# Scores eight steps ahead instead of nine, maxima transposed two steps ahead instead of three, in an attention kernel on eight cores

**Profile.** The page is one execution under the profiler, slowest core; times in us unless marked ns, Lnnn a source line. Parts: engine busy times, 40 slices in busy tenths (PEclk is TensorE's granted clock), DMA queues, the critical chain, the costliest instruction groups (busy, mean ns, idle before and its releaser), DMA issues.

```text
span 120.9 us, 2425 instructions; the slowest of 8 cores (119.5 to 120.9 us)
## 1 busy us (share of the span) xinstructions
PE 113.2 (94%) x870; PEld 38.9 (32%) x870; DVE 93.8 (78%) x115; ACT 88.2 (73%) x185; POOL 42.0 (35%) x117
## 2 busy tenths in 40 slices
PE   6999899999999999998999999899999989999940
PEld 2254535523222232222322223322322232332530
DVE  6328953999999999998999999899899890350350
ACT  4032553353899999998899999889999888883451
POOL 1081799989620933310302112031030221006030
PEclk9999999999999999999999999999999999999997
DMA  3860144833865665942006006003200000000202
GB/s 89 216 234 0 43 98 109 220 57 116 157 168 148 213 179 119 238 110 76 7 5 170 14 5 167 14 5 104 75 5 11 3 5 5 1 5 0 87 0 87
DMA packets 10156, 10.18 MB, mean 84 GB/s; under 512 B 2300, under 2 KB 7712, under 8 KB 10144
## 3 DMA queue, kind: packets, MB, share of 16 engines
q1 hardware_dynamic: 9552, 9.46, 29.9%
q0 software_dynamic: 256, 0.26, 0.9%
q10 hardware_dynamic: 336, 0.30, 0.8%
HBM read 4.25 MB, written 4.72 MB: 74 GB/s over the span
## 4 chain that ended last, share of the span: by engine, by line
PE 83%; ACT 8%; DVE 5%; issue 1%; POOLq 1%; POOL 0%
PE banks L526 21%; PE banks L486 16%; PE banks L506 10%; PE banks L560 6%; PE banks L536 6%; ACT probs L750 5%; PE banks L603 4%; PE banks L619 4%; PE banks L614 3%; DVE neg_max L882 3%; PE banks L599 2%; PE banks L543 2%; PE banks L607 2%; PE banks L640 2%; PE banks L551 1%; PE banks L634 1%
## 5 line engine op out<-in xcount | busy, mean ns | idle before, releaser
L882 DVE TENSOR_REDUCE neg_max<-banks 128x2 f32<-128x1024 f32 x64 | 74.5, 1220 | 2.4 <-PE banks L506 2.2
L750 ACT ACTIVATE probs<-banks 128x512 f32<-128x512 f32 x128 | 68.4, 597 | 6.1 <-PE banks L486 4.1
L486 PE MATMUL banks<-qk_slot 64*128 64x512 bf16 x128 | 38.3, 382 | 1.3 <-ACT probs L750 1.3
L506 PE MATMUL banks<-qk_slot 64*128 64x512 bf16 x128 | 35.6, 382 | 0.3 <-DVE neg_max L882 0.2
L526 PE MATMUL banks<-probs,v_slot 128*32 128x256 f32 x400 | 31.3, 390 | 0.0
L1021 POOL CAST max_parts<-neg_max 128x8 bf16<-128x8 f32 x16 | 3.0, 189 | 48.6 <-DVE neg_max L882 48.5
L486 PEld LDWEIGHTS banks<-qk_slot 64*128 64x128 bf16 x128 | 8.7, 93 | 26.9 <-ACT probs L750 18.1
L526 PEld LDWEIGHTS banks<-probs,v_slot 128*32 128x32 f32 x400 | 8.2, 108 | 17.1 <-issue 9.7
L506 PEld LDWEIGHTS banks<-qk_slot 64*128 64x128 bf16 x128 | 6.8, 93 | 4.1 <-DVE neg_max L882 3.1
L536 PE MATMUL banks<-probs,v_slot 128*32 128x512 f32 x56 | 7.0, 601 | 0.0
L603 PE MATMUL banks<-warm 128*128 128x512 bf16 x13 | 5.5, 594 | 0.9 <-POOL warm L962 0.9
(11 more groups left out here) (95 smaller groups left out, 107.6 us busy)
## 6 DMA issues: line engine op xcount, KB each, us to landing
qk_slot<-qk_scr SPq DMA_DIRECT2D x12, 256.0 KB, 3.8
qk_scr<-parts SPq DMA_DIRECT2D x4, 384.0 KB, 4.4
qk_scr<-qk_slot SPq DMA_DIRECT2D x4, 256.0 KB, 4.2
qk_scr<-parts SPq DMA_DIRECT2D x4, 256.0 KB, 4.2
x_all<-x_t SPq DMA_DIRECT2D x2, 256.0 KB, 4.1
qk_scr<-parts SPq DMA_DIRECT2D x4, 128.0 KB, 3.9
qk_slot<-parts SPq DMA_DIRECT2D x15, 32.0 KB, 1.9
qk_slot<-parts POOLq DMA_DIRECT2D x8, 32.0 KB, 1.9
```

Of the source, the lines that this page charges most:

```text
L486: pe.matmul(bank, qk_slot[rows, m, 1, u, P * c:P * c + P], qk_slot[rows, m, 0, u, :], start=True, stop=True).then_inc(t_full, 1)
L506: mm = pe.matmul(pair[:, h, :], qk_slot[rows, m, 0, u, P * c:P * c + P], qk_slot[rows, m, 1, u, :], start=True, stop=True)
L750: act.activation(probs[:, m % 2, c, u, h, :], next(shifted_banks), ACT.Exp, scale=SCALE).then_inc(p_ready, 1)
L882: dve.tensor_reduce(neg_max[:, n % 3, :, c], score_pair(step), AX.X, ALU.max, negate=True).then_inc(s_read, 1)
```

**Old kernel.**

- time, median of 3 runs: 122.44 us (122.33 to 124.31)
- profiled execution: 122.74 us, span of its slowest core 120.9 us
- spans of the 8 cores: 119.5 to 120.9 us
- busy, share of the span: PE 94%, DVE 78%, ACT 73%, GpSimd 35%
- score reductions, DVE: 64, 74.5 us busy, 1220 ns each
- exponentials, ACT: 128, 68.4 us busy, 597 ns each
- granted TensorE clock, slowest core: 0.993

**Reference program.**

```python
x = L0_attn_x                                   # (16, 512, 128) float32
xq, xk = rope(x @ wq.T), rope(x @ wk.T)         # 16 heads of 8
xv = x @ wv.T
scores = einsum('bqhd,bkhd->bhqk', xq, xk) / sqrt(8)
probs = softmax(scores, axis=-1)
out = einsum('bhqk,bkhd->bqhd', probs, xv) @ wo.T
x = layernorm(x + out)
x = layernorm(x + x @ sign(w).T)
```

**Patch.**

`LEAD` goes from 9 to 8 and `TURN` from 3 to 2. The lists of what is done at negative steps are moved by one, as the diff shows; `GATHER_AT`, `SPREADS_AT` and `SPARE_ROWS_AT` stay as they are. In the first step of each unit TensorE issues the scores ahead of both halves of the shifted scores; in the others they stay between the halves.

```diff
--- before.py
+++ after.py
@@ -44,8 +44,8 @@
 
 
 
-LEAD = 9
-TURN = 3
+LEAD = 8
+TURN = 2
 
 WARM, LIGHT_WARM, WARM_MORE, PAUSE = 11, 2, 2, 3
 LIGHT = P // 4
@@ -128,16 +128,16 @@
 
 W_ROUNDS, INPUT_ROUNDS = 3, TILES // 2 + 1
 ROUNDS = W_ROUNDS + INPUT_ROUNDS
-ROUNDS_AT = [-8, -7, -3]
-LATE_RAWS_AT = [-6, -5]
-
-
-FILLERS_AT = {-4: 1, -1: 1, 0: 2, 1: 2, 2: 2, 3: 2, 4: 2, 5: 2}
-
-ROPE_AT = [-9, -4]
+ROUNDS_AT = [-7, -6, -2]
+LATE_RAWS_AT = [-5, -4]
+
+
+FILLERS_AT = {-3: 1, -1: 1, 0: 2, 1: 2, 2: 2, 3: 2, 4: 2, 5: 2}
+
+ROPE_AT = [-8, -3]
 REST_AT = [-1, 7]
 LOW_AT = [9, 11]
-HIGH_AT = [-5, 6]
+HIGH_AT = [-4, 6]
 MIDDLE_AT = [8, 9]
 
 GATHER_AT = {1: 2, 5: 3, 17: 4, 25: 5, 33: 6, 41: 7}
@@ -663,9 +663,12 @@
                 if (d := duo_at(at, TURNED)) is not None:
                     turned_values(d)
                 step, ahead = shifted_step(at), score_step(at)
+                first_of_unit = at % TILES == 0
+                if ahead is not None and first_of_unit:
+                    scores(ahead)
                 if step is not None:
                     shifted_scores(step, 0)
-                if ahead is not None:
+                if ahead is not None and not first_of_unit:
                     scores(ahead)
                 if step is not None:
                     shifted_scores(step, 1)
```

**Effect.** Slower: a run takes 9.3% more time than it did.

| | before, same chip | changed | ratio, 95% interval |
|---|---|---|---|
| time, median | 123.63 us (6 runs) | 134.29 us (6 runs, 133.56 to 134.87) | 1.0929 [1.0869, 1.0989] |
| spans of the cores | 119.5 to 120.9 us | 127.7 to 132.4 us | |

9.3% slower.

What follows compares the result with a forecast made beforehand. TensorE, VectorE and ScalarE were taken as close to full, VectorE's reductions pacing the first steps. A late row costing 1.9 to 3.6 us, less some 1 us returned, gave +0.9 to +2.6, likeliest +2: 124.5 us, range 122.5 to 127.0.

Steps and rivals of the forecast that it cites:

- SyncE's order holds up the row of unit 1: Unit 1's maxima, issued behind gather and spare rows, land at 36.6 to 38.3 us; shifted step 4 begins 1.9 to 3.6 us later.
- steps 1 to 4 could start about 1.1 us earlier: First shifted steps, paced by VectorE's score reductions: eight steps of lead need one reduction fewer, about 1.1 us saved.
- rival of 121.4 us: Small rows don't queue behind large transfers, one step's slack hides the rest, 1.1 us stays saved; no separate chance given.
- the low clock: After the early stall: a lower clock would add a microsecond; named as a possibility, not in the sum.
- In later units the row is needed about 2.6 us after the transpose and lands at about 2.5, so I count nothing there: Rows of maxima in later units arrive just in time: zero counted, though a few tenths in each would add a microsecond.
- Part of it comes back: After the early stall VectorE is no longer tightest, and buffered scores let TensorE run up to one step, some 1 us, ahead.

**Why the prediction had the direction and missed the size.**

Forecast: slower, 124.5 us with a range to 127.0, and the largest chance, 0.52, on a change within 2%. Measured: 134.29 us. The main cause is that the row of maxima that opens a unit is turned (transposed) two steps ahead of its use instead of three. A row that nothing delays lands 1.8 us after its issue. From unit 3 on, where nothing was late, TensorE came to it 2.9 to 3.6 us after the issue in the kernel before and 2.1 to 2.7 us in the changed one. So a delay that had fitted in before now stops TensorE, and with it VectorE and ScalarE. Turning later alone, with every issue of SyncE in its old order, made the kernel before 5.65% slower (130.63 us). In the changed kernel SyncE's order adds to it, since the later row also fell behind large transfers: with the row ahead of them again the time went from 134.29 to 130.24 us.

**Right: SyncE's order holds up the row of unit 1.** The prediction put the issue at about 34.7 us and the landing at 36.6 to 38.3; the row went out at 34.74, landed 3.4 us later, and TensorE went on at 38.30, where it had done so at 34.73: 3.6 us later, the upper end of the forecast's 1.9 to 3.6. With SyncE's lists moved one step, so that the row leads again, the time was 130.24 us.

**Wrong: "steps 1 to 4 could start about 1.1 us earlier".** The prediction took VectorE's pace as the only bound. But in the kernel before, step 4 was already at its row's landing: issued at 31.88, it landed 2.7 us later, at 34.6, and the step began at 34.73:

```profile
L439 SPq DMA_DIRECT2D qk_slot<-max_t x1: 552/552/552, 31.9 to 31.9; - x1
...
DMA to landing us min/median/max: 2.7/2.7/2.7
```

A shorter lead can't start it sooner. (This step of the prediction fed its rival of 121.4 us, not its sum.) In the changed kernel GpSimd's order even made the split of those maxima 1.1 us later, a wait of 1.07 us; put back, it gave nothing while SyncE held the row, and with SyncE mended too it can't be told from noise (130.36 against 130.24 us): the row, issued earlier, landed up to 3.3 us after issue, and up to 1.2 us of waiting for it stayed.

**Wrong: the low clock, named as a risk and not counted.** TensorE waited 3.2 to 3.7 us on cores 2 to 5 and then ran at half clock; on cores 0, 1, 6 and 7 it waited 1.7 to 2.0 us there and kept the full clock. The stretches of 30 to 37, 37 to 44 and 44 to 51 us on core 5, then 37 to 44 us on core 7 (busy times of PE, PEld, DVE, ACT and GpSimd, then granted clock, DMA share, GB/s):

```profile
30.00:37.00 7.00, 4.05 (x23) 0.97 (x21) 5.88 (x6) 4.26 (x9) 3.07 (x11) 1.00 0.72 192
37.00:44.00 7.00, 5.70 (x25) 1.02 (x27) 2.17 (x2) 3.92 (x8) 1.05 (x1) 0.52 0.46 115
44.00:51.00 7.00, 6.64 (x69) 1.73 (x65) 5.88 (x6) 6.25 (x13) 3.35 (x8) 0.99 0.54 147
```

```profile
37.00:44.00 7.00, 6.65 (x60) 1.94 (x56) 5.94 (x5) 7.00 (x17) 3.80 (x8) 1.00 0.42 142
```

At 0.52 of the clock, which is the 1.2 GHz level for nearly the whole stretch, core 5, which still waited until 38.3, started 25 matmuls where core 7 started 60, and its next unit took 7.08 us against 4.77: 2.3 us. On cores 2 to 4, whose half clock began later and was shorter, that unit took 6.0 us, 1.3 us more.

**Wrong: "In later units the row is needed about 2.6 us after the transpose and lands at about 2.5, so I count nothing there".** This is the largest miss. The forecast used the median landing for every row, and with it a term of zero. The rows of units 6, 8 and 13 landed 3.3 to 3.7 us after issue on the slowest core, and those units' predecessors took 4.2 us more than before. The delay comes from a 16 KB fetch of instructions on one of the 16 DMA engines, about one step behind the row: on the slowest cores the fetches stayed near their steps of the program (23.4, 31.3 and 50.9 before, 22.9, 31.1 and 51.3 in the changed kernel), and the rows moved a step later, onto them. Shifting TensorE's code by 48 instructions, with nothing changed in the loop, took the fetch 2.1 steps away from the row of unit 13, its wait of 0.8 to 1.4 us vanished on all cores, and the time fell from 130.36 to 127.54 us (both with SyncE's and GpSimd's order mended; the ratio to the kernel before from 1.0527 to 1.0265). From a row's issue to the start of the fetch it is, by core, 2.0 to 3.4 us before and 0.9 to 1.6 in the changed kernel at unit 6 (on two cores before, the fetch began 0.3 us ahead of the issue), 2.2 to 2.5 and 1.2 to 1.9 at unit 8, and 1.6 to 1.8 and 0.8 to 1.6 at unit 13. Before, the rows of units 8 and 13 landed in 1.8 us on every core, that of unit 6 in 2.2 at most. Even a landing of 3.7 us would have stopped TensorE there by some 0.1 to 0.8 us only, an estimate from the 2.9 to 3.6 us between issue and use. The Trainium skill, page "Runtime: NRT & Kernel Launch", section "Instruction fetch mechanics", says that an engine's code is refilled by DMA in blocks of 16 KiB, 256 instructions; the trace agrees with the size, seven packets of 16,384 bytes from 20 us on.

**Wrong: "Part of it comes back".** Nothing did. The units without a late row took 4.76 to 4.82 us against 4.66 to 4.72 before, and the unit right behind the stall took 4.77 on a core that kept its clock, against 4.71 to 4.76 before. So the forecast's 1 us of return was a loss of about 0.1 us a unit. Nor was the new order of the scores to blame for the total: with the scores put back between the halves the kernel took 136.43 us, and its wait for the row of unit 1 grew to as much as 4.8 us.

Left open in part: the last 2.1 to 2.4 us. The two cores without any late row from unit 2 on still took that much longer over their 64 steps than the kernel before: 0.3 to 0.4 us in each of units 2 and 14, 0.2 us in units 5 and 9, up to 0.4 us in unit 0 and some 0.1 us in most others. The traces tell some of it. With the later turn alone unit 14 has 0.5 us more (5.25 against 4.76) and units 5 and 9 their 0.2 us (5.89 against 5.69), so these come with the turn. Units 3, 4, 6, 7, 8 and 10, where no row was late, took 28.2 us together before, 28.4 with the later turn alone, 28.8 with the lead of eight and the new order of the scores, and 28.8 with the lead of eight and the old order. So most of that part came with the lead, and not with the order. Why a shorter lead or a later turn costs this much without a late row isn't shown, and a lead of eight with the old turn was not run.

**What to carry to other kernels.**

When a stage number is changed, every list that is keyed by the same step numbers moves against it: print the order in which the DMA issuer and each helper engine come to their work, before and after, and look for a large transfer that has passed a small urgent one. Slack ahead of a small DMA should be judged by its slowest landing, not its median: 1.8 us was the median here and 3.7 us the case that stopped TensorE. And before a shorter lead is counted as a gain, look whether the first step that it should bring forward already waits for a transfer.

**What the hardware showed that was not expected.**

- A fetch of instructions delays data: one 16 KB packet of about 1 us on one DMA engine made a 16 KB transfer that is spread over all engines land in 3.3 to 3.7 us instead of 1.8 on the slowest core. Where the boundary falls depends on how many instructions stand before it; 48 tiny ones at the start, outside the loop, made the kernel with SyncE's and GpSimd's order mended 2.8 us faster (130.36 to 127.54 us).
- A shift of the code does not move each fetch alike: the one near step 51 moved by about 2.1 steps on all cores, the one near step 31 by more than a step on two of eight, and a row that had been on time, that of unit 3, was late on four.
- A single wait of TensorE of 3.2 us or more was followed by the half clock on every core that had it in the changed kernel. It is no sharp rule: in the changed kernel itself one core waited 1.76 us for the row of unit 8 and had the half clock behind it; with the scores put back between the halves a core waited 3.25 us and kept the full clock; and with SyncE's lists and GpSimd's subtraction moved, waits of 1.79 and 1.67 us on two cores were followed by the half clock.
